# Reordering the last layer's software pipeline: values, attention and softmax steps across three engines

### Which function is being tuned?

```python
def _L3_gnn_ref(x, adj, Wq, bq, Wk, bk, Wv, bv, Wo, bo):
    q = (x @ Wq + bq).reshape(b, n, H, HD)
    k = (x @ Wk + bk).reshape(b, n, H, HD)
    v = (x @ Wv + bv).reshape(b, n, H, HD)
    scores = jnp.einsum('bqhd,bkhd->bhqk', q, k) / jnp.sqrt(jnp.float32(HD))
    scores = scores + (1.0 - adj)[None, None, :, :] * -1000000000.0
    attn = jax.nn.softmax(scores, axis=-1)
    out = jnp.einsum('bhqk,bkhd->bqhd', attn, v).reshape(b, n, d)
    return out @ Wo + bo
...
h = jnp.maximum(_layernorm(x, axis=-1), 0.0)
x = x + _L3_gnn_ref(h, adj, L3_gnn_Wq, ...)
```

### What does the change do?

In the last layer, TensorE projects v of the next pair after attend and after the first turn of prob, ScalarE takes copy_pT of quarters 2 and 3 ahead of the second quarter of exponentials and the other copies ahead of the fourth quarter, and VectorE copies k right after q and inverts the last quarter's sums at the start of the next period. No step is added or dropped.

```diff
 TensorE, period(p, b)
                         project_q(p + 1)
                         project_k(p + 1)
-                        project_v(p + 1)
                     if has(p, 1):
                         attend(p - 1, 1 - b)
                     if has(p, 0):
                         turn_prob(p, 0)
+                    if has(p, 0, PAIRS - 1):
+                        project_v(p + 1)
                     if has(p, 0, PAIRS - 2):
                         turn(p + 2, b)
...
 ScalarE, period(p)
                     if has(p, 0):
                         exponentials(p, 0)
-                        exponentials(p, 1)
                     if has(p, 1, PAIRS + 1):
                         copy_pT(p - 1, 2)
                         copy_pT(p - 1, 3)
                     if has(p, 0):
+                        exponentials(p, 1)
+                    if has(p, 0):
                         exponentials(p, 2)
-                        exponentials(p, 3)
                     if has(p, 1, PAIRS + 1):
                         copy_o(p - 1)
                     if has(p, 0):
                         copy_pT(p, 0)
+                        exponentials(p, 3)
...
 VectorE, last_periods()
+                    inverse(LAST - 1, 3)
                     for r in range(R):
                         mask_max(LAST, r)
...
 VectorE, period(p, b); the guards by has() are left out here
+                    inverse(p - 1, 3)
                     mask_max(p, 0)
                     low_h(p + 1)
                     update(p - 2)
                     mask_max(p, 1)
                     inverse(p, 0)
                     mask_max(p, 2)
                     copy_q(p + 1)
+                    copy_k(p + 1)
                     inverse(p, 1)
                     mask_max(p, 3)
-                    copy_k(p + 1)
                     moments(dve, p + 3, dstep, 1 - b)
                     mean_variance(dve, p + 3, dstep, 1 - b)
                     inverse(p, 2)
                     copy_v(p + 1, 1 - b)
-                    inverse(p, 3)
                     root_argument(dve, p + 3, dstep, stats_ready, 1 - b)
                     low_o(p - 1)
```

More of the change, by code:

```diff
@@ L1560, in period @@
                 def period(p, b):
-                    norms = p + 3 < PAIRS
-                    mask_max(p, 0)
-                    if p > 0:
+                    if has(p, 1, PAIRS + 1):
+                        inverse(p - 1, 3)
+                    if has(p, 0):
+                        mask_max(p, 0)
+                    if has(p, 1, PAIRS - 1):
                         low_h(p + 1)
-                    if p > 1:
+                    if has(p, 2, PAIRS + 2):
                         update(p - 2)
[L1567 to L1572, removed]
-                    copy_k(p + 1)
-                    if norms:
+                    if has(p, 0):
+                        mask_max(p, 1)
+                        inverse(p, 0)
+                        mask_max(p, 2)
+                    if has(p, 0, PAIRS - 1):
+                        copy_q(p + 1)
+                        copy_k(p + 1)
+                    if has(p, 0):
+                        inverse(p, 1)
+                        mask_max(p, 3)
+                    if has(p, 0, PAIRS - 3):
                         if p > 0:
@@ L1578, in period @@
                         mean_variance(dve, p + 3, dstep, 1 - b)
-                    inverse(p, 2)
-                    copy_v(p + 1, 1 - b)
-                    inverse(p, 3)
-                    if norms:
+                    if has(p, 0):
+                        inverse(p, 2)
+                    if has(p, 0, PAIRS - 1):
+                        copy_v(p + 1, 1 - b)
+                    if has(p, 0, PAIRS - 3):
                         root_argument(dve, p + 3, dstep, stats_ready, 1 - b)
-                    if p > 0:
+                    if has(p, 1, PAIRS + 1):
                         low_o(p - 1)
```

### What did one profiled run look like?

One profiled execution on the slowest core, in us unless ns is written; L12 is line 12 of the kernel. 1 busy time (PEld: TensorE's weight loads), 2 busy tenths in 40 slices (PEclk: granted clock), 3 DMA queues, 4 the chain that ended last, 5 costly groups with the idle time before them and its releaser, 6 DMA issues.

```text
span 726.5 us, 22713 instructions
## 1 busy us (share of the span) xinstructions
PE 703.5 (97%) x6938; PEld 656.1 (90%) x6938; DVE 607.5 (84%) x2618; ACT 559.5 (77%) x1892; POOL 462.7 (64%) x585
## 2 busy tenths in 40 slices
PE   6999999999999999999998999999999999999996
PEld 5999999998788787889997899999999999999995
DVE  5898988886789898689997888888888888888875
ACT  3666565655688888976765988998899889988995
POOL 2445555464477777678984766766676667666762
PEclk9999999999999999999999999999999999999998
DMA  7323310000000000000000000000000000000001
GB/s 242 83 80 90 99 29 0 0 0 1 0 1 2 1 2 0 2 1 1 0 0 1 17 31 15 29 29 29 15 29 29 30 19 25 29 29 24 20 30 45
DMA packets 21701, 20.18 MB, mean 28 GB/s; under 512 B 2448, under 2 KB 21648, under 8 KB 21648
## 3 DMA queue, kind: packets, MB, share of 16 engines
q1 hardware_dynamic: 19456, 18.16, 8.1%
q10 hardware_dynamic: 2192, 1.44, 0.7%
HBM read 11.21 MB, written 8.39 MB: 27 GB/s over the span
## 4 chain that ended last, share of the span: by engine, by line
PE 87%; DVE 7%; issue 3%; ACT 2%; DMA 1%; POOL 0%; ACTq 0%; DVEq 0%
PE bank L395 43%; PE bank L1275 8%; PE bank L385 5%; PE bank L1261 5%; PE bank L166 5%; PE bank L1285 4%; PE bank L478 4%; PE bank L835 4%; PE bank L425 3%; PE bank L375 3%; DVE xs L853 1%; PE bank L459 1%; DVE att L1041 1%; PE bank L873 1%; DMA wk<-in_L_gnn_Wk_dram 1%
## 5 line engine op out<-in xcount | busy, mean ns | idle before, releaser
L1370 ACT ACTIVATE prob<-wide,small 128x128 f32<-128x128 f32 x504 | 196.1, 393 | 28.7 <-DVE small L1483 28.7
L1444 POOL TENSOR_TENSOR prob<-prob,small 128x512 f32<-128x512 f32 x127 | 132.1, 1041 | 102.3 <-DVE small L1497 100.6
L1483 DVE CUSTOM_DVE_ANT_0 wide<-bank,mbias 128x128 f32<-128x128 f32 x512 | 115.8, 282 | 29.7 <-PE bank L1261 29.7
L1370 ACT ACTIVATION_READ_ACCUMULATOR prob<-wide,small 128x1 f32 x504 | 95.4, 189 | 0.0
L155 POOL TENSOR_TENSOR rstd<-vare,mhalf 128x2 f32<-128x2 f32 x104 | 73.6, 707 | 20.7 <-DVE vare L144 20.5
L1275 PE MATMUL bank<-ident,prob 128*128 128x128 f32 x512 | 73.7, 277 | 2.1 <-POOL prob L1444 2.1
L634 POOL TENSOR_TENSOR rnorm<-norm,mhalf 128x2 f32<-128x2 f32 x32 | 22.2, 695 | 81.3 <-ACT relsq L575 81.3
L1390 ACT COPY probT<-bank 128x512 f32<-128x512 f32 x127 | 70.0, 578 | 4.9 <-PE bank L1275 3.3
L129 DVE BATCH_NORM_STATS2 stats<-xs 128x6 f32<-128x256 f32 (+1 forms) x176 | 65.5, 414 | 5.4 <-DMA xs<-in_x_dram 4.6
L239 POOL TENSOR_SCALAR xn<-xs,nmean,rstd 128x256 f32<-128x256 f32 x120 | 65.4, 555 | 5.5 <-POOL rstd L155 5.5
L1275 PEld LDWEIGHTS bank<-ident,prob 128*128 128x128 f32 x512 | 57.2, 141 | 8.8 <-issue 5.9
(11 more groups left out here) (163 smaller groups left out, 1867.8 us busy)
## 6 DMA issues: line engine op xcount, KB each, us to landing
out_dram<-xs SPq DMA_DIRECT2D x31, 256.0 KB, 2.1
xs<-in_x_dram SPq DMA_DIRECT2D x29, 256.0 KB, 2.7
xs<-in_x_dram ACTq DMA_DIRECT2D x1, 512.0 KB, 7.6
xs<-in_x_dram ACTq DMA_DIRECT2D x1, 256.0 KB, 3.8
wq<-in_L_gnn_Wq_dram SPq DMA_DIRECT2D x1, 256.0 KB, 3.4
wk<-in_L_gnn_Wk_dram ACTq DMA_DIRECT2D x1, 256.0 KB, 5.1
wv<-in_L_gnn_Wv_dram SPq DMA_DIRECT2D x1, 256.0 KB, 6.1
w<-in_L_gnn_W_dram SPq DMA_DIRECT2D x1, 256.0 KB, 7.4
```

What stands on the lines that cost most here:

```text
L1370: ins = nc.scalar.activation(prob[:, r, i, :], wide[:, r, i, :], ACT.Exp, bias=nmax[r][:, i:i + 1], scale=-1.0, accum_out=rsum[r][:, i:i + 1])
L1444: nc.gpsimd.tensor_tensor(prob[:, r, :, :], prob[:, r, :, :], rinv[r].unsqueeze(2).to_broadcast([128, QUAD, N]), ALU.mult).then_inc(prob_r ...
L1483: nc.vector.tensor_tensor_reduce(out=wide[:, r, i, :], in0=SS[r][:, i * N:(i + 1) * N], in1=mbias[:, :], scale=-1.0, scalar=3e38, op0=ALU. ...
```

### How fast was the old version?

| | |
|---|---|
| median of 3 runs | 728.24 us (727.82 to 729.29) |
| profiled execution, its time and its span | 729.29 us, 726.5 us |
| TensorE matmul busy | 703.5 us, 97% |
| TensorE weight load busy | 656.1 us, 90% |
| VectorE busy | 607.5 us, 84% |
| ScalarE busy | 559.5 us, 77% |
| GpSimd busy | 462.7 us, 64% |
| granted TensorE clock, mean | 0.997 |

### Faster or slower?

The kernel now needs 0.77% more time.

The changed kernel takes 734.13 us (median of 4 runs, 732.96 to 734.44) against 728.03 us for the kernel before on the same chip: ratio 1.0077, 95% interval 1.0061 to 1.0092. It is slower by 6.1 us, and 1.7 us above the top of the predicted range.

What follows compares the result with a forecast made beforehand. The prediction took TensorE to bound the last layer, with a steady term of 0; 728.24 us plus 0.6 us (0.02 us in each of 31 periods) was rounded to 728.8 us, range 726.6 to 732.4.

Steps and rivals of the forecast that it cites:

- TensorE is full in the last layer: Last layer, TensorE: 0.0 us idle from 420 to 700 us, same matmuls, so 10.34 us per period stays; steady term 0.
- What shrinks is the cover: Between the start of project_v and scores: 3.98 us before, only turn and one turn of prob after, 0.97 us.
- That leaves some 0.2 us for two semaphore hops: Between project_v and scores: 0.97 us less 0.06 us overhang and 0.69 us copy_v leaves some 0.2 us, if VectorE is free.
- only 0.02 us a period: Last layer: cost added for the shrunken slack of val, 0.02 us in each of 31 periods, 0.6 us.
- The strongest way to the other side: VectorE work ahead holds up copy_v; scores wait 0.1 to 0.15 us every period, about 732 us; slower by over 0.2%: 0.33.
- The tail was taken as unchanged: End of the kernel: the tail's order on ScalarE was claimed to be unchanged.
- lets attend start 1.5 us earlier: Last layer: ScalarE's copies of pT 2 and 3 before the second quarter of exponentials let attend take project_v's slot, 1.5 us earlier.

### Why was the prediction wrong?

The main cause: the changed kernel is 6.1 us slower (734.13 against 728.03 us) because v is projected so late that the matmuls of the next scores wait for its copy, 0.17 us in each of 28 full periods (4.9 us of 5.9 in the traces) and 0.5 us in the one before the last. The scores do not read this copy; they overwrite the bank from which it is taken. With that move alone in the old kernel the time was 733.25 us beside 727.68 (ratio 1.0073), and with the changed kernel's order kept and the copy of v cut to half its width, 0.43 us instead of 0.69, it was 728.43 us beside 728.20 for the old kernel.

Point by point, as the prediction had it:

- TensorE is full in the last layer, so the moves bring no gain, and the new order of its blocks costs nothing by itself. Right for the gain, and right to 0.02 us a period for the cost: with the copy of v cut to half the period was 10.36 us in the new order, 10.34 in the old kernel. The new orders on ScalarE and VectorE changed nothing there either: with v put back before attend 29 periods took 299.84 us, in the old kernel 299.56.
- What shrinks is the cover between the projection of v and the scores, one turn (a transposition) of the normalised x of a pair to come and one of prob, 0.97 us. Right, and it was the path that decided.
- Of the 0.97 us I took off 0.06 us, by which the block of v overhangs the start of the next block, and 0.69 us for the copy. "That leaves some 0.2 us for two semaphore hops", and I added only 0.02 us a period. This step failed, by its size: no row stood behind either hop. In the changed kernel the block of v overhangs by 0.16 us and the copy starts 0.04 us after its shown end, which is 0.20 us after the next block starts (596.97 against 596.77). The copy lasts 0.69 us, and scores follow its end by 0.24 us. That makes 1.13 us under 0.97 us of cover, 0.16 us too much. The term was 0.17 us a period by the starts of scores, not 0.02, and 28 times that is what the traces show. A price of the hop back was in the trace of the kernel before, at the start of the last layer: its copy of v ended at 389.97 us, and the scores that waited for it began 0.26 us later, at 390.23 us. That hop alone is more than the 0.2 us left for both.
- The strongest way to the other side put the wait down to VectorE's work ahead of the copy. Its size was near (0.1 to 0.15 us a period and 732 us; it was 0.17 us and 734.13 us), the cause was not: VectorE stood idle for 0.34 us before the copy. What was too long is the chain from TensorE to VectorE and back.
- The tail was taken as unchanged, and the period without the turn of a pair to come was given the same 0.02 us. It has 0.44 us less cover: its scores waited 0.55 us, and it took 10.55 us instead of 10.03. Nor is ScalarE's order the same in the tail: in the period of pair 30 the last quarter of exponentials now stands behind the copy of the output of pair 29.
- "ScalarE copies pT 2 and 3 before the second quarter of exponentials, which lets attend start 1.5 us earlier". Attend needed no help: with the old order of ScalarE it started 1.53 us after k, as with the new one. In the last periods the new orders can cost: with v put back and the new orders kept, the kernel was still 1.7 us slower than before (729.35 against 727.68 us), with a wait of 1.29 us on the last quarter's division of pair 30. Which of the new orders does it was not tried; the trace points to ScalarE's.

The two lines of the old kernel with the hop of 0.26 us, VectorE and then TensorE:

```profile
389.28 0.69 DVE L1476 TENSOR_TENSOR val<-bank,rows 128x512 f32<-128x512 f32 x1 [0.72 <-PE bank L395]
...
390.23 1.17 PE L1261 MATMUL bank<-kT,qT 32*128 32x128 f32 x32 [0.99 <-DVE val L1476]
```

The Trainium skill, in its page "Perfetto Trace Analysis", section "Per-instruction lifecycle: what the profiler-reported window actually captures", says that the end shown for a TensorE instruction is an estimate, and that the time in which a semaphore's update reaches the other engines lies outside of the window of a VectorE instruction. The traces here agree: the v block of 1.65 us overhung its successor's start by 0.16 us, and 0.24 to 0.26 us passed between the end of a copy and the matmuls that it released.

### What carries over to other kernels?

When a producer is moved closer to its consumer on a full engine, add up the round trip: from the producer's start to the start of the copy on the other engine, the copy, and back to the first matmul, each from a place in the trace where the engine did wait (here 1.69 + 0.69 + 0.24 = 2.62 us). Compare it with the sum of the start-to-start steps of the producer and of what now lies between it and its consumer (1.49 + 0.44 + 0.53 = 2.46 us). Look at the periods at the ends of the loop too, where a covering block is missing. A small wait on a pipelined engine may stand nowhere as idle time; the distance of starts shows it.

### What did the hardware show that was not expected?

- A wait of 0.16 us a period was invisible as idle time of matmuls in most periods: the group of scores had 2.6 us of idle in 280 us and no releaser, though the periods had grown by 4.4 us there (26 times 0.17). With v projected behind the turn of the pair to come, under 0.44 us less of cover, the idle time shown was 0.53 us and every full period named the copy of v.
- The same 12 matmuls of k took 1.43 us from their start to the next block's when v followed and 1.53 us when attend followed, with the old order on ScalarE and VectorE as with the new one. The blocks around gave back 0.1 us in the changed order, and 0.05 us with v projected ahead of the first turn of prob. Why is open.
- In the profiled executions of the old and of the changed kernel a block of 12 output matmuls near the end took 2.90 us, against 1.65 us in the experiments. The granted clock was 0.50 of full speed there, which is 1.2 GHz (before from 716 to 719 us, after from 722 to 725 us). From its start to the next block's it took 2.70 us in both, against 1.92 us at full clock with v moved alone, so it takes no part in the difference. The eight turns of prob behind it do: they took 2.12 us in the changed kernel and 1.89 us before, 0.23 us of the loss in the traces. TensorE had waited 1.3 and 0.7 us just ahead in both; with half of the copy of v it waited 1.29 and 0.73 us there and the clock stayed at full speed, so what brings it down is open.
